# Mixture-of-experts tail of a two-layer block: tokens routed batch by batch into fixed expert regions, W1 loaded per tile, results added by scatter

### What is the reference?

```python
# x: (4, 1024, 256); NUM_EXPERTS = 8, TOP_K = 2, hidden width 1024
h = layernorm(x2, ln2_g, ln2_b)                 # x2: x plus the attention's output
flat = h.reshape(-1, 256)                       # 4096 tokens
logits = flat @ gate_W + gate_b                 # (4096, 8)
top_v, top_i = top_k(logits, 2)
w = softmax(top_v)                              # a weight for each of the two experts
out = 0
for e in range(8):
    mid = gelu(flat @ exp_W1[e] + exp_b1[e])    # 256 -> 1024
    y_e = mid @ exp_W2[e] + exp_b2[e]           # 1024 -> 256
    out = out + w_full[:, e:e+1] * y_e
result = x_in + gb * (x2 + out)                 # gb: one row of 256 for each batch
```

### What does the change do?

- Routing is done for each batch as soon as its gate is: counts of the batch, slots, and the softmax weights. Each expert has a fixed region of 4096 + 128 rows in `xs_d`. For each of a batch's 8 tiles of tokens, four indirect DMAs scatter the rows (two, from the chip, without `flat_d`) and a record of 5 numbers for each row (`mt_d`: its weight, in the column of its batch, and the token's number).
- After the third batch, 16 full tiles are picked; they are processed by jobs in the batch order (`tile_jobs`), and their W2 is loaded there as well. The other 55 tiles follow in a loop, after the last batch.
- W1 isn't resident: each tile loads its expert's W1, 1 MB, into one of two buffers.
- Each tile's result is multiplied by its rows' weights and `gb` on VectorE, and added to `acc_d` in memory by an indirect DMA with an adding write. `base_out` writes its rows to `acc_d` beforehand. Each of these scatters waits for the one before.
- The end is one copy of 4 MB from `acc_d` to the output. The gathers and combinations are gone.
- The order's parameters change: ScalarE's changes of function now have a cost and a penalty in it, and TensorE's penalty is 13.0 where it was 8.0. Buffers on the chip are placed anew.

The diff, cut to its core:

```diff
-SWITCH = 0.2
-REACH = 0.25
+SWITCH = {"pe": 0.2, "act": 1.3}
+REACH = 0.13
-TURN = 8.0
+TURN = {"pe": 13.0, "act": 20.0}
...
+    jobs.append(job("pe", "count", b, cost=0.6, after=[("top2", b)], kind="f32", banks="side"))
+    jobs.append(job("act", "chance", b, cost=0.25, kind="exp", after=[("top2", b)]))
+    jobs.append(job("dve", "route", b, cost=4.5, after=[("count", b), ("chance", b)], frees=("count", b)))
+    for t in range(TT):
+        jobs.append(job("pool", "send", b, t, cost=5.2, lag=2.5, after=[("route", b)]))
+    if b == B - 2:
+        jobs.append(job("dve", "early_tiles", cost=3.5, after=[("route", b)]))
+    if b == B - 1:
+        jobs.append(job("dve", "late_tiles", cost=5.0, after=[("route", b)]))
+        for e in range(NE):
+            jobs.append(job("pool", "pad", e, cost=1.1, lag=2.5, after=[("late_tiles",)]))
...
+def tile_jobs():
+    for e in range(NE):
+        jobs.append(job("sp", "w2_in", e, cost=0.1, lag=6.0, after=[("w2_in", e - 1)] if e else
+                        [("vc", B - 1, 3), ("qk2", B - 1, 7), ("ln4", B - 1, 1), ("send", B - 2, TT - 1), ("base_out", B - 2)]))
+    jobs.append(job("sp", "consts_in", cost=0.2, lag=5.0, after=[("w2_in", NE - 1), ("score", last - 1, NSTEP - 1, HG - 1)]))
...
+    def down(j):
+        jobs.append(job("pe", "dn", j, cost=3.6, after=[("gelu", j, 1)], kind="f32", banks="side"))
+        jobs.append(job("dve", "yout", j, cost=1.0, after=[("dn", j), ("gain", j)] + [("put", j - 2)] * (j > 1), frees=("dn", j)))
+        jobs.append(job("pool", "put", j, cost=1.1, lag=2.5, after=[("yout", j)] + [("put", j - 1)] * (j > 0)))
...
+            def send(b, t):
+                for n in range(2):
+                    to = bass.IndirectOffsetOnAxis(ap=slot_i[:, n, t:t + 1], axis=0)
+                    pool.indirect_dma_start(xs_d, to, h[b % 2][:, t], None).then_inc(s_sent[b], 16)
+                    pool.indirect_dma_start(mt_d, to, mt[:, t, n], None).then_inc(s_sent[b], 16)
...
+            def add_out(k, slot):
+                pool.indirect_dma_start(acc_d, bass.IndirectOffsetOnAxis(ap=mt_in[:, slot, MW - 1:MW].bitcast(I32), axis=0),
+                                        yo[:, k], None, compute_op=ALU.add).then_inc(s_put, 16)
...
+            def put_late(i, n):
+                pool.wait_ge(s_yo, i + (EARLY + 1))
+                pool.wait_ge(s_put, i * 16 + 16 * EARLY)
+                add_out(n % 2, n % 8)
...
+            def x_next(i, n):
+                row = at(row_i, i + EARLY, DUMMY)
+                if n >= 2:
+                    sp.wait_ge(s_tx, i - 1)
+                sp.wait_ge(s_put, i * 16 + 16 * (EARLY - 7))
+                tile_in(row, n % 2, n % 8)
+            def w1_next(i, n):
+                e = at(te_i, i + EARLY, NE - 1)
+                if n >= 2:
+                    sp.wait_ge(s_mid, i * 2 - 2)
+                w1_load(e, n % 2)
+            def sp_step(i, half, n):
+                if not isinstance(i, int) or i + 1 < LATE:
+                    x_next(i + 1, n + 1)
+                w1_next(i, n)
...
+            sp.wait_ge(s_put, 16 * TILES)
+            sp.dma_start(out.rearrange("b (q t) d -> (b q) (t d)", q=P // B),
+                         acc_d[0:B * T].rearrange("(p t) d -> p (t d)", p=P)).then_inc(s_fin, 16)
...
+            def shares(k, slot):
+                dve.tensor_scalar(share[:, k], gb4[:, 0], mt_in[:, slot, 0:1], None, ALU.mult)
+                for b in range(1, B):
+                    dve.drain()
+                    dve.scalar_tensor_tensor(out=share[:, k], in0=gb4[:, b], scalar=mt_in[:, slot, b:b + 1], in1=share[:, k],
+                                             op0=ALU.mult, op1=ALU.add)
+                dve.drain()
+            def y_scaled(e, k, bank, sign):
+                dve.tensor_tensor(yo[:, k], ps[:, bank, 0:D], b2s[:, bass.ds(e, 1)].rearrange("p o d -> p (o d)"),
+                                  ALU.add).then_inc(sign, 1)
+                dve.drain()
+                dve.tensor_tensor(yo[:, k], yo[:, k], share[:, k], ALU.mult).then_inc(s_yo, 1)
```

More of the change, by code:

```diff
@@ L67 @@
 MAX_FILLS = [fills_of(half) for half in range(CHUNKS)]
+NE, HID = 8, 1024
+HC = HID // P
+NTT = B * TT
+TILES = 2 * NTT + NE - 1
+EARLY = 16
+REG = B * T + P
+DUMMY = NE * REG
+MW = 5
 Job = namedtuple("Job", "eng name args cost lag after kind banks frees")
@@ L423, in place @@
         cost = j.cost
[L424 to L427, removed]
+        if j.kind and j.kind != self.kind[j.eng]:
+            cost += SWITCH[j.eng]
+            self.kind[j.eng] = j.kind
         if j.banks:
@@ L564, in build @@
         rs = sb("rs", [P, P])
+        yT = sb("yT", [P, BANK])
+        mcol = sb("mcol", [P, 2, CHUNKS, UNITS])
+        mrow = sb("mrow", [UNITS, CHUNKS, NPART, P], BF16)
+        rinv4 = sb("rinv4", [P, 4, HG])
+        iota_e = sb("iota_e", [P, NE])
+        iota_n = sb("iota_n", [P, NTT])
+        tokf = sb("tokf", [P, TT])
+        reg0 = sb("reg0", [P, NE])
+        run_n = sb("run_n", [P, NE])
+        used = sb("used", [P, NE])
+        te_i = sb("te_i", [P, TILES], I32)
+        row_i = sb("row_i", [P, TILES], I32)
+        slot_i = sb("slot_i", [P, 2, TT], I32)
+        mt = sb("mt", [P, TT, 2, MW])
+        arena = nc.sbuf_base
+        w0 = sb("w0_qkv", [P, 3, KC, D])
+        wgu = sb("w0_gate_up", [P, 2, KC, INNER])
+        wdn = sb("w0_down", [P, IC, D])
+        wa = sb("w1_attn", [P, KC, 2 * D])
+        w1 = sb("w1_qkv", [P, 3, KC, D])
+        downto = sb("downto", [P, P])
+        mod_a = sb("mod_a", [P, 8, D])
+        mod_g = sb("mod_g", [P, 2, D])
+        GA0, SB0, CB0, GB0, SA1, CA1, GA1, ALPHA1 = range(8)
+        SB1, CB1, GB1 = range(3)
+        x1, x2, h0 = (sb(name, [P, TT, D]) for name in ("x1", "x2", "h0"))
+        side_at = nc.sbuf_base
+        qT = sb("qT", [P, KC, T])
+        kT = sb("kT", [P, KC, T])
+        v0 = sb("v0", [P, TT, D])
+        E = sb("E", [P, T])
+        ET = sb("ET", [P, TT, P])
         nb = sb("nb", [P, TT])
@@ L659, in build @@
[L659 to L677, removed]
+        b2s = later("b2s", [P, NE, D])
+        assert place[0] <= qs_at[1]
+        def scratch(at, *shape):
+            size = 1
+            for n in shape:
+                size *= n
+            part = v[:].rearrange("p t d -> p (t d)")[:, at:at + size]
+            if len(shape) == 2:
+                part = part.rearrange("p (a b) -> p a b", b=shape[1])
+            return part
@@ new lines, in build @@
+        hot1, hot2, hot, tot, scan_a, scan_b = (scratch(TT * NE * k, TT, NE) for k in range(6))
+        which = scratch(384, TT, 2)
+        slot_f = scratch(400, 2, TT)
+        wt = scratch(416, 2, TT)
+        wdiff = scratch(432, TT)
+        toki = scratch(440, TT)
+        count_n, ntile, cum_a, cum_b, first, place_of, zidx = (scratch(448 + NE * k, NE) for k in range(7))
+        pad_i = scratch(504, NE).bitcast(I32)
+        te_f, row_f = (scratch(512 + (TILES - EARLY) * k, TILES - EARLY) for k in range(2))
@@ L820, in batches_end, with steps @@
             eng.wait_ge(s_batch, 5)
+        LATE = TILES - EARLY
+        def steps(eng, step):
+            for i in range(5):
+                step(i, i // 2, i)
+            with eng.Fori(0, (LATE - 7) // 8) as eight:
+                for n in range(5, 13):
+                    step(eight * 8 + n, eight * 4 + n // 2, n)
+            for i in range(LATE - 2, LATE):
+                step(i, i // 2, i)
         def run(eng, jobs):
@@ new lines, in at, with w1_load, w1_in @@
+            def at(table, j, top):
+                return sp.value_load(table[0:1, bass.ds(j, 1)] if not isinstance(j, int) else table[0:1, j:j + 1],
+                                     min_val=0, max_val=top)
+            def w1_load(e, k):
+                sp.dma_start(w1c[:, k], A["W1"][bass.ds(e, 1)].rearrange("o (c p) n -> p (o c) n", p=P)).then_inc(s_w1[k], 16)
+            def w1_in(j):
+                if j >= 2:
+                    filled(sp, "up", j - 2, 1)
+                w1_load(at(te_i, j, NE - 1), j % 2)
@@ new lines, in tile_in, with x_get @@
+            def tile_in(row, k, slot):
+                sp.dma_start(xg[:, k], xs_d[bass.ds(row, P)]).then_inc(s_xg[k], 16)
+                sp.dma_start(mt_in[:, slot], mt_d[bass.ds(row, P)]).then_inc(s_xg[k], 16)
+            def x_get(j):
+                if j == 0:
+                    sp.wait_ge(s_tab, 1)
+                    for b in range(B - 1):
+                        sp.wait_ge(s_sent[b], 64 * TT)
+                if j >= 2:
+                    filled(sp, "xturn", j - 2)
+                if j >= 8:
+                    sp.wait_ge(s_put, 16 * (j - 7))
+                tile_in(at(row_i, j, DUMMY), j % 2, j % 8)
@@ L1347, in products_copy, with chance, xcopy, gelu_half @@
                 act.copy(yT[:], ps[:, YB]).then_inc(s_yT, 1)
-            act_jobs = {"turn1_out": turn1_out, "qk0_out": qk0_out, "v0_out": v0_out, "exp0": exp0,
+            def chance(b):
+                act.wait_ge(s_wdiff, b + 1)
```

(192 more changed lines are left out.)

611 lines of the change are left out of this document (263 added, 348 removed).

### Where does the old version spend its time?

How to read it: one execution, slowest core, us unless ns; L and a number is a source line. 1 busy time by engine, 2 the same in 40 slices (tenths; PEclk the granted TensorE clock), 3 DMA queues, 4 the chain that set the end, 5 groups by cost and what they waited for, 6 DMA issues and landing times.

```text
span 3256.9 us, 46933 instructions
## 1 busy us (share of the span) xinstructions
PE 2559.5 (79%) x15311; PEld 1557.3 (48%) x15312; DVE 1713.9 (53%) x3088; ACT 1259.9 (39%) x2939; POOL 675.3 (21%) x821
## 2 busy tenths in 40 slices
PE   2365789888999989899996888998687159999980
PEld 1133444445444445444443444443343159999970
DVE  6015645768655578666566766665464112222226
ACT  0111234444555443355453345644444023333320
POOL 1002330224410134140112411131201520000016
PEclk8677989899999989899997999998798579999995
DMA  3600030002321211122100112210220821111116
GB/s 107 140 0 0 13 93 21 21 1 59 106 40 21 40 32 49 30 75 52 40 21 32 59 21 54 65 41 31 71 48 14 330 83 37 37 35 35 35 54 182
DMA packets 202649, 181.41 MB, mean 56 GB/s; under 512 B 63258, under 2 KB 193114, under 8 KB 202330
## 3 DMA queue, kind: packets, MB, share of 16 engines
q1 hardware_dynamic: 196318, 162.26, 18.6%
q0 software_dynamic: 6144, 16.79, 1.6%
HBM read 113.38 MB, written 64.81 MB: 55 GB/s over the span
## 4 chain that ended last, share of the span: by engine, by line
PE 46%; issue 23%; DVE 10%; POOLq 6%; POOL 5%; SPq 3%; DMA 3%; DVEq 2%; ACT 2%; ACTq 0%
PE ps L2113 8%; PE ps L2126 7%; PE ps L2021 6%; PE ps L2069 5%; PE ps L2051 4%; DVE mcol L1653 4%; PE ps L1921 3%; PE ps L1894 3%; PE ps L1937 2%; DMA ks<-parts_d 2%; POOL cmb L1197 2%; POOL xs_d L1185 2%; SPq L915 1%; PE ps L2024 1%; PE ps L1965 1%
## 5 line engine op out<-in xcount | busy, mean ns | idle before, releaser
L1340 ACT ACTIVATE er<-ps 128x512 f32<-128x512 f32 (+3 forms) x1536 | 657.1, 495 | 641.9 <-PE ps L2055 296.3
L1653 DVE TENSOR_REDUCE mcol<-ps 128x1 f32<-128x768 f32 (+6 forms) x704 | 694.0, 1026 | 339.9 <-PE ps L2024 331.3
L2021 PE MATMUL ps<-ks,qs 96*128 96x512 bf16 (+3 forms) x1536 | 416.6, 352 | 125.7 <-DMA ks<-parts_d 72.5
L2051 PE MATMUL ps<-qs,ks 99*128 99x512 bf16 (+3 forms) x1536 | 446.4, 345 | 30.9 <-ACT er L1340 18.1
L2069 PE MATMUL ps<-er,vg 128*32 128x512 f32 (+3 forms) x3072 | 323.0, 507 | 5.2 <-ACT er L1340 4.2
L2021 PEld LDWEIGHTS ps<-ks,qs 96*128 96x128 bf16 x1536 | 132.8, 104 | 307.0 <-DVE mcol L1653 140.0
L2051 PEld LDWEIGHTS ps<-qs,ks 99*128 99x128 bf16 x1536 | 149.7, 101 | 249.5 <-ACT er L1340 146.4
L2113 PE MATMUL ps<-xgT,w1c 128*128 128x128 f32 x2272 | 268.2, 277 | 1.1 <-DVE w1c L1787 1.1
L2113 PEld LDWEIGHTS ps<-xgT,w1c 128*128 128x128 f32 x2272 | 262.2, 194 | 1.5 <-issue 1.4
L2126 PE MATMUL ps<-W2s,midT 128*128 x1136 | 256.8, 379 | 0.0
L2024 PE MATMUL ps<-mask_q,identb 128*128 128x128 bf16 x1024 | 232.3, 239 | 0.0
(11 more groups left out here) (257 smaller groups left out, 3530.4 us busy)
## 6 DMA issues: line engine op xcount, KB each, us to landing
parts_d<-split_p SPq DMA_DIRECT2D x64, 384.0 KB, 2.9
qs<-parts_d SPq DMA_DIRECT2D x64, 192.0 KB, 3.2
qs<-parts_d SPq DMA_DIRECT2D x192, 64.0 KB, 3.0
ks<-parts_d SPq DMA_DIRECT2D x64, 192.0 KB, 3.5
ks<-parts_d SPq DMA_DIRECT2D x192, 64.0 KB, 3.3
xs_d<-zero SPq DMA_DIRECT2D x1, 9088.0 KB, 45.1
xg<-xs_d SPq DMA_DIRECT2D x71, 128.0 KB, 2.0
ys_d<-yo SPq DMA_DIRECT2D x71, 128.0 KB, 1.7
```

The source lines that it names most:

```text
L1340: act.activation(er[:, piece % ER, off:], ps[:, bank, off:], ACT.Exp, scale=SCALE1).then_inc(s_read["act"], 1)
L1653: dve.reduce_max(units, part, AX.X, negate=True).then_inc(s_read["dve"], 1)
L2021: mm = pe.matmul(part, qs[slot][0:STACK, half, hh, qt % 4 * P:(qt % 4 + 1) * P], ks[slot][0:STACK, lo // BANK, hh, 0:n], start=True, stop= ...
L2051: mm = pe.matmul(ps[:, bank, off:], ks[slot][0:STACK + NPART, kt // 4, hh, kt % 4 * P:(kt % 4 + 1) * P], qs[slot][0:STACK + NPART, qc, hh, ...
```

### What were the times without the change?

| what | before |
|---|---|
| median of 3 runs | 3262.48 us |
| profiled execution, its own time | 3258.61 us |
| its span in the trace | 3256.9 us |
| TensorE (PE) busy | 2559.5 us, 79% |
| VectorE (DVE) busy | 1713.9 us, 53% |
| ScalarE (ACT) busy | 1259.9 us, 39% |
| GpSimd (POOL) busy | 675.3 us, 21% |
| moved by DMA | 181.41 MB, mean 56 GB/s |
| mean granted TensorE clock | 0.89 of full |

### What happened to the run time?

The edit saved 5.2% of the run time.

| what | before | after |
|---|---|---|
| median | 3261.93 us (4 runs, 3260.66 to 3271.61) | 3094.22 us (4 runs, 3086.89 to 3096.39) |
| ratio, 95% interval | | 0.9476 (0.9452 to 0.9500) |
| profiled execution, its span | 3258.61 us, 3256.9 us | 3086.89 us, 3084.8 us |
| PE, DVE, ACT, POOL busy | 79, 53, 39, 21% | 83, 56, 41, 26% |
| moved by DMA | 181.41 MB | 223.84 MB |

The change takes 168 us off, 5.2%. The profiled execution is the fastest of the four; spans are compared with its 3084.8 us.

What follows compares the result with a forecast made beforehand. The prediction took TensorE to bound the tile loop: batches and early tiles end at 2625 us, 399 us of loop and 8 of first loads give 3032, the tail 3057, slower batches add 15 to 20; forecast 3075 us, range 3020 to 3160.

Steps and rivals of the forecast that it cites:

- The end: Behind the last tile: a last scatter, 5 us, and one copy of 4 MB, 20 us, instead of 97 us.
- The loop: After the batches: 55 tiles x 7.25 us = 399 us, TensorE-bound, hiding W1 loads (5 us) and adding scatters (5 to 7 us).
- serial scatters of 11.5 us: In the loop: adding in memory makes scatters 11.5 us a tile, 55 tiles 632 us, about 3300 us; slower at all: 0.05.
- The gap: Before the late tiles: 40 scatters take about 50 us, batches end near 2610, batches and 16 early tiles both done by 2625.
- The batches: Three earlier batches: 32 GpSimd scatters (42 us) in each, longer DVE chains and a changed order add 15 to 20 us.

### Why was the prediction right, and where it was lucky?

The time was forecast at 3075 us (3020 to 3160), and the measured one is 3094.22 us, from 3261.93.

**Main cause.** Two parts make up most of the 168 us. First, the 32 combination steps with their 64 gathers are gone: with that end alone exchanged for one copy of 4 MB, the kernel before took 3181.6 against 3260.3 us, 77 us less by the ratio. Second, 16 expert tiles run in the hole of TensorE's work at the end of the batches: with the tiles held back behind the batches, the changed kernel took 3170.8 us, 77 us more. Some 17 us of these are a second start of the tiles that only the kernel with the tiles held back has, so the overlap itself is worth nearer 60. The rest of the 168 us, 14 to 31 us, is the net of routing by batch, of a gap that needs fewer scatters in a row and no loading of all weights, and of the new order; it wasn't taken apart.

**The end.** Forecast: 5 us for the last scatter and 20 us for the copy, instead of 97. Measured: 23.3 us from the start of the last adding scatter but one, the copy 14.8 of it, instead of 98.7. Right; the store at 3158 that the forecast called the last is the last but one, too (the last starts at 3161.3), which moves both figures by 3 to 4 us and their difference hardly at all.

**The loop.** Forecast: 55 tiles x 7.25 us = 399 us, bound by TensorE; a W1 load of 5 us and an adding scatter of 5 to 7 us hidden under it. Measured: TensorE was busy in 389 of 389 us at the full granted clock, the load took 5.1 us, an adding scatter 1.54 us of issue and 3.8 us from its start to landing, and where adding scatters followed each other directly their pitch was 4.55 us. Right, with the scatter a little cheaper than forecast; serial scatters of 11.5 us, which the forecast named as the strongest way to a slower kernel, were far off. The Trainium skill, "DMA: Bandwidth & Descriptors", section "Rules for kernel authors", says that an accumulating DMA reads its destination and writes it later, so that another write between the two is lost, and asks for a wait on the earlier DMA; no run here took the wait away, and the pitch of 4.55 us is the one with it.

**The gap.** Before the late tiles start, the early tiles, the batches and GpSimd's scatters must all be done. Forecast: the last batch is routed at 2555 us, 40 scatters at 1.27 us take it to some 2610, the early tiles end at 2625, and first loads of 8 us bring the first late product to 2633; 15 to 20 us for the slower batches come on top of all. Measured: the first scatter of the last batch came at 2569 and the first late product at 2664. The first of these fits, as the last gate came 20 us later than before (2554 against 2534) and 15 to 20 had been booked for the batches. The stretch between the two was 94 us where 78 had been forecast. This is the mis-sized term. From its first scatter of the last batch to its last before the loop GpSimd took 82 us where the forecast allowed 70, and from there to the first product it took 12 where the forecast had 8. The forecast had counted only 40 scatters for GpSimd, and it has 8 adding scatters there too, stood 4 us before the first pad, and the last five adding scatters waited for one another (2632 to 2654), before all engines could meet. Mixing the order of these scatters left the time at 3090.8 us, while 16 scatters fewer took it to 3075.6 us. So the number of GpSimd's scatters bounds that stretch and not their order. The 16 us too little are most of the distance from 3075 to the 3085 us of the profiled execution; the other terms were a few us too large.

**The batches.** Forecast: 15 to 20 us more, from the added scatters, longer chains on VectorE and a changed order. The last product of attention came 19 us later (2516 against 2497), so the size was right, but by luck: two larger effects nearly cancel. The new order's parameters alone brought that product forward by 19 us in the kernel before (2478; 3243.6 against 3260.3 us in all). All the rest of the change but the overlap, with the tiles held back, put it back by 17 us, to 2495, and running tiles in between by another 21, to 2516. That is a price of 38 us, twice what was forecast, and the new order paid half of it. With the old parameters the changed kernel took 3144.5 us. The forecast took the order for a small cost; it is worth 16 us with the old jobs and 50 us with the new ones. Why it is worth so much more there isn't shown; it isn't by fewer changes of ScalarE's function, of which there are 40 in the changed kernel with either set of parameters. The parts don't add up (77, 77 and 50 are 204, not 168), since one was measured in the kernel before and two in the kernel after.

### What carries over to other kernels?

A stage that leaves the busiest engine idle can be filled with work of the stage behind it, but look at what bounds the hole itself: here 48 indirect DMAs on GpSimd, one after another, whose order didn't matter and whose number did. Adding results in memory with scatters did away with the stage that gathered and combined them at no cost in the loop, since one serial scatter (4.55 us) was shorter than the time of a tile (7.25 us); no run tried a longer one. And when many new jobs enter a fixed order, try the order's parameters with them in place: the same parameters were worth three times as much with the new jobs as with the old ones, so a part tested alone can tell little of its worth in the whole.

### What did the runs show of the hardware?

- A scatter that adds costs GpSimd more than a plain one: 1.54 us of issue against 0.96 us for the same 128 rows of 1 KB, and 3.8 us from its start to landing. The number of bytes hardly counts in the issue: a record of 20 bytes for each row took 0.96 us, like a row of 1 KB. The Trainium skill, "Perfetto Trace Analysis", section "DMA Instruction — SWDGE (GPSIMD)", says that the profile ends such an instruction when its descriptors are generated, not when the data has moved; the trace agrees, with 1.54 us in the profile and 3.8 us to landing.
- A copy of 4 MB from memory to memory landed in 14.5 to 14.8 us in the six kernels that have it, some 280 GB/s each way (4.19 MB in 14.8 us).
- A pause of TensorE costs more than itself. With the tiles held back, the granted clock was 0.50 (1.2 GHz) in the 50 us without products and 0.62 in the 25 us in which they began again, and 1.00 (2.4 GHz) after that. Behind the 10 us pause between the 16 and the 55 tiles the first 32 products took 5.16 us, and 3.74 us one tile later.
